# Second layer of a two-layer network on one core: score products on alternating row halves, row norms for four items ahead, and a re-ordered pipeline step

## The chip, the cores and the metric

The kernel runs on one core of a Trainium2 chip. The time is the device time of one execution in microseconds. The time before is the median of 3 runs, 635.54 us (634.65 to 638.98). The profile is of one more execution, of 638.4 us.

## The reference

Sixteen items of 128 rows x 128 columns go through two layers. All is float32.

```python
# layer 0, per item: attention with 16 heads of 8, then a feed-forward of 512 (gelu)
x = x + gate1 * (softmax(QK' / sqrt(8)) V @ Wo + bo)
x = x + gate2 * (gelu(h @ W1 + b1) @ W2 + b2)
# layer 1, per item: attention with 16 heads of 64; q and k are normed per head
h = _ln(x, ln1_g, ln1_b) + shift
q, k, v = split(h @ Wqkv.T)              # 3 x 16 heads x 64
q, k = _ln(q, qn_g, qn_b), _ln(k, kn_g, kn_b)
o = softmax(q k' / 8) v
x = x + o @ Wout.T
# then: gate, top 256 of 2048 rows for each of 8 experts, expert MLPs, scatter-add
```

## The kernel before

Every engine has its own instruction list, written by hand, and waits on counting semaphores (`S["c_..."]` in the second layer). What is written first on an engine runs first, so the order of the calls in each engine's `step1` is the order of work.

The second layer is a software pipeline over the 16 items. `step1(b, ...)` works on four items at once: item m = b+2 in the front (row norm, transpose, projection), n = b+1 in the middle (head norms, transposes of q and k, first scores), b in attention, t = b-1 in the tail (output projection, residual, gate). Steps 0 and 1 are written out, steps 2 to 13 are a hardware loop, steps 14, 15 and 16 are written out with parts missing. This is who does what:

- **PE (TensorE)**: `turn_x1` transposes the normed rows, `project1(m, j)` makes four 512-wide pieces of q and k (three products each), `turn1(n, j)` transposes the normed pieces, `value_proj1` makes v. `scores1(n, g)` makes plain bf16 scores, four heads a group, that serve only to find the row maxima. `scoresT1(b, g)` makes the exact fp32 scores, transposed, four heads a group, and then adds minus the row maximum by one 128x512 bf16 product with `diag`. `values1(b, g)` multiplies the exponentials with v. `turn_o1` and `project_o1` are the tail.
- **DVE (VectorE)**: `stats1`/`norm1` (row norm of the item), `hidden1` (scale and shift, rounded and remainder part, line 1198 to 1203), `keep_h` (a copy, line 1236), `reduce_sq` (sums of squares), `scale_qk` (line 1218), `maxima` (line 1227), `scale_o`, and the tail.
- **ACT (ScalarE)**: `squares` (copy and square of a projected piece), `exps`, `turned`, `copy_v`, `copy_oT`.
- **POOL (GpSimd)**: reciprocal roots as an add and a power: `norm_x1` for the item's rows, `norms(m, j)` for the heads, one for the tail; and `spread_max` (line 1667), which makes `diag` from the maxima.

A head has 64 rows of q and k, so a score product uses one half of PE's rows: even heads rows 0 to 63, odd heads rows 64 to 127. A group g has heads of one parity:

```python
def head1(g, i):
    return 8 * (g // 2) + 2 * i + g % 2
```

Group g of `scoresT1` goes to PSUM bank g%2, group g of `scores1` to bank `SB[g % 2]`, which is 0 or 2; `values1` uses banks 5 and 6, the projections 3 and 4.

Of the kernel before, what the change touches and what calls it, by code (L numbers as in the profile page):

```python
# [16 lines left out]
GH = 4  # L17
# [30 lines left out]
def cond_seq_kernel(nc, x, const, param, w_ada, wqkv0, wo, w1, w2, w_ada1, wqkv1, wout,  # L48
# [9 lines left out]
    with ctx:  # L58
# [84 lines left out]

        sq = sb("sq", [128, 2, 512])
# [112 lines left out]
        SB = (0, 2)  # L257
# [34 lines left out]
        def _(pe):  # L292
# [290 lines left out]
            def scores1(n, g):  # L583
                if g >= 2:
                    pe.wait_ge(S["c_m"], n * NG + g - 1)
                elif later(n):
                    if g == 0:
                        pe.wait_ge(S["c_e"], n * NG - 1)
                    else:
                        pe.wait_ge(S["c_m"], n * NG)  # L590
                pe.wait_ge(S["c_qkT"], n * 4 + 3 + g // 2)
                for i in range(GH):
                    h = head1(g, i)
                    mm = nc.tensor.matmul(PS[:, SB[g % 2], 128 * i:128 * i + 128], hi(QT[rows64(h), h // 2, :]),  # L594
                                          hi(KT[rows64(h), h // 2, :]), start=True, stop=True)
                mm.then_inc(S["c_s"], 1)
# [26 lines left out]
            def step1(b, front1, front2, attn, tail):  # L623
# [5 lines left out]
                if attn:  # L629
                    scoresT1(b, 0)  # L630
                    scoresT1(b, 1)
# [5 lines left out]
                if attn:  # L637
                    scoresT1(b, 2)
# [11 lines left out]
                elif tail:  # L650
                    project_o1(t, 1, 4)
                if front1:
                    project1(m, 2)
                if attn:
                    scoresT1(b, 3)
                if front1:
                    project1(m, 3)
# [14 lines left out]
                if front2:  # L672
                    turn1(n, 3, front1)
                    scores1(n, 0)
                    scores1(n, 1)
                    value_proj1(n, 0)
                    scores1(n, 2)
# [4 lines left out]
                if front2:  # L682
                    value_proj1(n, 1)
                    scores1(n, 3)
# [16 lines left out]
            scores1(0, 0)  # L701
            scores1(0, 1)
            value_proj1(0, 0)
            scores1(0, 2)
            scores1(0, 3)
            value_proj1(0, 1)
# [85 lines left out]
        def _(act):  # L792
# [89 lines left out]
            def step1(b, front1, front2, attn, tail):  # L882
# [24 lines left out]
                if front1:  # L907
                    squares(m, 0)
                if attn:
                    exps(2)  # L910
                if front1:
                    squares(m, 1)
                    squares(m, 2)
                if attn:
                    exps(3)
                if front1:
                    squares(m, 3)
                if front2:
                    turned(n, 0)
                    turned(n, 1)  # L920
                    turned(n, 2)
                    turned(n, 3)
# [877 lines left out]
```

## Time and profile before

| | |
|---|---|
| median of 3 runs | 635.54 us |
| the profiled execution | 638.4 us |
| span of its instructions | 636.6 us |
| PE busy | 553.4 us (87%) |
| DVE busy | 403.0 us (63%) |
| ACT busy | 279.1 us (44%) |
| POOL busy | 337.0 us (53%) |
| mean granted PE clock | 0.939 of full speed |

The profiled execution lies 2.9 us above the median and 1.8 us above its own span. Step 0 of the second layer begins on PE at 216 us, each of the loop's steps takes 20.0 us, and the last tail product of the layer ends at 528 us. Busy time counts overlapping instructions of an engine once; a matmul's recorded duration holds the time in which it drains, so the time from one start to the next says what a product costs in a row of products. An fp32 product is recorded as two instructions, so `x8` on line 521 is four products.

### The profile page before, as it was taken

The page shows a single profiled execution, that of the slowest core. Times are in us where ns is not written, and L with a number is a line of the kernel's source. Part 1 is how long each engine was busy: PE and PEld are TensorE (multiplying, and loading weights), DVE is VectorE, ACT ScalarE, POOL GpSimd, SP SyncE. Part 2 cuts the span into 40 slices and gives each one's busy share as a digit, 9 for nine tenths or more (in the row PEclk, how much of TensorE's full clock was granted, in tenths as well). Part 3 has the DMA queues.
Part 4 walks back from the last instruction along what each step waited for, and adds up shares of the span by engine and source line. Part 5 has one row for each costly group of instructions (what it writes and reads, how often), then busy time and mean ns, then how long its engine had stood idle before and what let it go on. Part 6 is the DMA issues. An engine that isn't in the chain of part 4 may idle for free.

```text
span 636.6 us, 13265 instructions
## 1 busy us (share of the span) xinstructions
PE 553.4 (87%) x4153; PEld 417.0 (66%) x4185; DVE 403.0 (63%) x1064; ACT 279.1 (44%) x508; POOL 337.0 (53%) x400
## 2 busy tenths in 40 slices
PE   3999999999899999999999999999999994428920
PEld 2566666666444678878788787888878883417920
DVE  2465666566776876787767877677866637681410
ACT  1233333333545576555766557655566431003410
POOL 1564455555415786556765567655776220026753
PEclk9999999999999999999999999999999995556975
DMA  8400000000011000000000000000000004001322
GB/s 291 178 2 0 0 0 0 0 0 2 2 59 74 1 1 2 2 0 0 0 0 0 0 0 0 0 0 0 0 0 0 2 2 136 0 12 43 42 21 21
DMA packets 10920, 14.19 MB, mean 22 GB/s; under 512 B 912, under 2 KB 9488, under 8 KB 10512
## 3 DMA queue, kind: packets, MB, share of 16 engines
q1 hardware_dynamic: 8080, 11.72, 5.3%
q0 software_dynamic: 2816, 2.16, 2.5%
q8 instruction: 13, 0.21, 0.1%
q14 instruction: 11, 0.09, 0.1%
HBM read 10.67 MB, written 3.21 MB: 22 GB/s over the span
## 4 chain that ended last, share of the span: by engine, by line
PE 68%; issue 12%; POOL 8%; DVE 7%; DMA 3%; ACT 0%; SPq 0%; DVEq 0%; POOLq 0%; ACTq 0%
PE PS L521 8%; PE PS L307 8%; PE PS L326 8%; PE PS L536 7%; PE PS L546 4%; PE PS L618 3%; PE PS L550 3%; PE PS L547 3%; PE PS L761 3%; PE PS L773 3%; PE PS L337 3%; PE PS L324 2%; PE PS L594 2%; PE PS L724 2%; PE PS L349 2%
## 5 line engine op out<-in xcount | busy, mean ns | idle before, releaser
L1599 POOL TENSOR_TENSOR rq<-sse,mhalf 128x8 f32<-128x8 f32 x64 | 105.2, 1643 | 7.9 <-POOL sse L1595 5.7
L1611 POOL TENSOR_TENSOR Qm<-qT,K 128x512 f32<-128x512 f32 x64 | 65.2, 1041 | 72.2 <-DVE qT L1024 61.0
L521 PE MATMUL PS<-QT,KT 64*128 64x128 f32 x512 | 73.9, 285 | 4.0 <-issue 4.0
L803 ACT ACTIVATE EX<-PS 128x512 f32<-128x512 f32 x64 | 38.3, 598 | 88.8 <-PE PS L326 88.8
L521 PEld LDWEIGHTS PS<-QT,KT 64*128 64x128 f32 x512 | 61.7, 187 | 14.6 <-issue 14.4
L326 PE MATMUL PS<-Qm,kT 128*128 128x512 f32 x128 | 70.4, 632 | 0.0
L1667 POOL TENSOR_TENSOR Qm<-identb,mneg 128x512 bf16<-128x512 bf16 x64 | 66.1, 1055 | 3.9 <-DVE mneg L1227 3.9
L858 ACT ACTIVATE qr<-PS 128x512 f32<-128x512 f32 x64 | 38.5, 602 | 60.2 <-DVE qn L1218 40.3
L536 PE MATMUL PS<-Va,EX 128*128 128x65 f32 x512 | 62.5, 270 | 0.2 <-issue 0.2
L536 PEld LDWEIGHTS PS<-Va,EX 128*128 128x128 f32 x512 | 61.2, 192 | 1.1
L1210 DVE TENSOR_REDUCE ss<-sq 128x8 f32<-128x512 f32 x64 | 43.6, 682 | 21.3 <-ACT sq L861 21.3
L1218 DVE TENSOR_TENSOR qn<-qr,rq 128x512 f32<-128x512 f32 x64 | 55.7, 891 | 1.2 <-issue 0.2
L889 ACT ACTIVATE EX<-PS 128x512 f32<-128x512 f32 x64 | 38.3, 599 | 40.1 <-remote 26.0
L1595 POOL TENSOR_TENSOR sse<-ss,epsT 128x8 f32<-128x8 f32 x64 | 13.3, 208 | 71.2 <-DVE ss L1210 71.2
L1033 DVE TENSOR_REDUCE mneg<-PS 128x4 bf16<-128x512 f32 x64 | 42.6, 685 | 7.8 <-PE PS L349 7.7
L1227 DVE TENSOR_REDUCE mneg<-PS 128x4 bf16<-128x512 f32 x64 | 42.4, 686 | 3.7 <-PE PS L594 1.7
L307 PE MATMUL PS<-K,qn 128*128 128x128 f32 x256 | 38.9, 275 | 2.6 <-ACT sq L861 0.8
L979 ACT ACTIVATE gB<-PS,P 128x256 f32<-128x256 f32 x32 | 13.4, 471 | 62.4 <-PE PS L761 62.3
L1716 POOL DMA_INDIRECT GX<-rows,idx x16 | 15.6, 978 | 44.7 <-DVE idx L1557 40.4
L861 ACT ACTIVATE sq<-PS 128x512 f32<-128x512 f32 x64 | 38.5, 601 | 0.0
L1309 DVE RECIPROCAL rec<-PS 128x4 f32<-128x4 f32 x64 | 11.4, 179 | 41.4 <-PE PS L536 41.4
L1730 POOL DMA_INDIRECT out<-EX,idx x16 | 25.2, 1576 | 18.1 <-DVE EX L1576 7.8
(204 smaller groups left out, 1193.5 us busy)
## 6 DMA issues: line engine op xcount, KB each, us to landing
FC<-in_fc SPq DMA_DIRECT2D x2, 2048.0 KB, 11.2
FC<-in_wqkv SPq DMA_DIRECT2D x1, 1536.0 KB, 9.2
rows<-R SPq DMA_DIRECT2D x1, 1088.0 KB, 5.7
out<-X SPq DMA_DIRECT2D x1, 1024.0 KB, 5.1
X<-in_x SPq DMA_DIRECT2D x1, 896.0 KB, 7.5
W<-in_w SPq DMA_DIRECT2D x2, 256.0 KB, 7.9
Wout<-in_wout SPq DMA_DIRECT2D x1, 512.0 KB, 9.1
B2S<-in_b2s SPq DMA_DIRECT2D x1, 512.0 KB, 10.2
```

The source lines that it names most:

```text
L307: return nc.tensor.transpose(o, i, ident)
L326: mm = nc.tensor.matmul(bank(g % 2), kT[:, :], Qm[:, GH * g:GH * g + GH, :], start=False, stop=True, skip_group_check=True)
L521: nc.tensor.matmul(PS[:, g % 2, 128 * i:128 * i + 128], KT[rows64(h), h // 2, :], QT[rows64(h), h // 2, :], start=(i == 0), stop=False, sk ...
L536: mm = nc.tensor.matmul(PS[:, 5 + g % 2, w * i:w * i + w], EX[:, GH * g + i, :], Va[:, head1(g, i), :], start=True, stop=True)
L858: nc.scalar.activation(qr[:, j, :], bank(4 - j % 2), ACT.Copy).then_inc(S["c_qr"], 1)
L1033: V.tensor_reduce(mneg[:, GH * g:GH * g + GH], bank(2 + g % 2).rearrange("p (h k) -> p h k", h=GH), AX.X, ALU.max, negate=True).then_inc(S ...
L1210: V.tensor_reduce(ss[:, j, :], sq[:, j % 2, :].rearrange("p (h d) -> p h d", d=HD1), AX.X, ALU.add)\
L1218: V.tensor_tensor(qn[:, j, :].rearrange("p (h d) -> p h d", d=HD1), qr[:, j, :].rearrange("p (h d) -> p h d", d=HD1), rq[:, j, :].unsqueez ...
L1227: V.tensor_reduce(mneg[:, GH * g:GH * g + GH], bank(SB[g % 2]).rearrange("p (h k) -> p h k", h=GH), AX.X, ALU.max, negate=True).then_inc(S ...
L1599: Q.tensor_tensor(o, ve, mhalf[:, 0:w], ALU.pow).then_inc(s_out, 1)
L1611: Q.tensor_tensor(Qm[:, GH * g:GH * g + GH, :], qT[:, :].unsqueeze(1).to_broadcast([128, GH, 128]), k("headmask")[:, GH * g:GH * g + GH].u ...
L1667: Q.tensor_tensor(diag[:, GH * g:GH * g + GH, :], identb[:, :].unsqueeze(1).to_broadcast([128, GH, 128]), mneg[:, GH * g:GH * g + GH].unsq ...
```

## The change

Seven things change in the second layer; the first layer's attention and the expert part stay.

1. `scoresT1(b, q)` makes two groups in one call, 2q and 2q+1, taking a head of each in turn, so that neighbouring products use opposite row halves and different banks. The two `diag` products follow. Before, each group was followed by its own.
2. `scores1(n, q)` does the same; its banks are 5 and 2 in place of 0 and 2. So it waits for `scale_o(b, 2)`, and `values1(b, 0)` waits for the third `maxima`.
3. The row statistics are made for four items at once, in the first layer's feed-forward part (`stats1(0)` to `stats1(3)`), with one reciprocal root on POOL for four items. In the loop `stats1` and `norm_x1` are gone.
4. PE's order in a step: the second pair of exact scores stands between `project_o1` and `project1(m, 2)`; `values1(b, 2)` stands ahead of `turn1(n, 0)`; both `value_proj1` stand ahead of the second pair of plain scores.
5. DVE's order: `norm1(m)` first, `hidden1(m)` after two `scale_qk`, both `scale_o(0)` and `scale_o(1)` behind it.
6. ACT's order: `exps(2)` and `exps(3)` together between `squares(m, 1)` and `squares(m, 2)`.
7. Ahead of step 0, DVE waits for all four reciprocal roots.

```diff
-        SB = (0, 2)
+        SB = (5, 2)
@@ TensorE
-            def scoresT1(b, g):
-
-                pe.wait_ge(S["c_m"], b * NG + max(g + 1, 3))
-                if later(b) or g >= 2:
-                    pe.wait_ge(S["c_e"], b * NG + g - 1)
+            def scoresT1(b, q):
+
+                if later(b) or q:
+                    pe.wait_ge(S["c_e"], b * NG + 2 * q)
 
                 for i in range(GH):
-                    h = head1(g, i)
-                    nc.tensor.matmul(PS[:, g % 2, 128 * i:128 * i + 128], KT[rows64(h), h // 2, :],
-                                     QT[rows64(h), h // 2, :], start=(i == 0), stop=False, skip_group_check=True)
-                pe.wait_ge(S["c_dg"], b * NG + g + 1)
-                mm = nc.tensor.matmul(bank(g % 2), onesb[:, :], diag[:, GH * g:GH * g + GH, :], start=False, stop=True,
-                                      skip_group_check=True)
-                mm.then_inc(S["c_sT"], 1)
+                    for g in (2 * q, 2 * q + 1):
+                        h = head1(g, i)
+                        nc.tensor.matmul(PS[:, g % 2, 128 * i:128 * i + 128], KT[rows64(h), h // 2, :],
+                                         QT[rows64(h), h // 2, :], start=(i == 0), stop=False, skip_group_check=True)
+                for g in (2 * q, 2 * q + 1):
+                    pe.wait_ge(S["c_dg"], b * NG + g + 1)
+                    mm = nc.tensor.matmul(bank(g % 2), onesb[:, :], diag[:, GH * g:GH * g + GH, :], start=False,
+                                          stop=True, skip_group_check=True)
+                    mm.then_inc(S["c_sT"], 1)
...
                 if g == 0:
                     pe.wait_ge(S["c_v"], b * 2 + 2)
+                    pe.wait_ge(S["c_m"], b * NG + 3)
...
-            def scores1(n, g):
-                if g >= 2:
-                    pe.wait_ge(S["c_m"], n * NG + g - 1)
+            def scores1(n, q):
+                if q:
+                    pe.wait_ge(S["c_m"], n * NG + 2)
                 elif later(n):
-                    if g == 0:
-                        pe.wait_ge(S["c_e"], n * NG - 1)
-                    else:
-                        pe.wait_ge(S["c_m"], n * NG)
-                pe.wait_ge(S["c_qkT"], n * 4 + 3 + g // 2)
+                    pe.wait_ge(S["c_o"], n * NG - 1)
+                    pe.wait_ge(S["c_m"], n * NG)
+                pe.wait_ge(S["c_qkT"], n * 4 + 3 + q)
...
+                if attn:
+                    scoresT1(b, 1)
                 if front1:
                     project1(m, 2)
-                if attn:
-                    scoresT1(b, 3)
-                if front1:
                     project1(m, 3)
+                if attn:
+                    values1(b, 2)
                 if front2:
                     turn1(n, 0, front1)
-                if attn:
-                    values1(b, 2)
@@ VectorE
+            def stats1(n):
+                dve.wait_ge(S["b_x2"], n + 1)
+                if n:
+                    dve.wait_ge(S["c_mv"], n)
+                for j in range(4):
+                    ins = V.bn_stats(st1[:, j, :], X[:, 4 * n + j, :])
+                ins.then_inc(S["c_st"], 1)
+                dve.wait_ge(S["c_st"], n + 1)
+                for j in range(4):
+                    ins = V.bn_aggr(mv1[:, 4 * n + j, :], st1[:, j, :])
+                ins.then_inc(S["c_mv"], 1)
...
             add_ff(2)
+            stats1(2)
             keep_h(0)
             hidden1(1)
...
             maxima(0, 3)
+            stats1(3)
+            dve.wait_ge(S["c_rs"], NB)
...
+                if front1:
+                    norm1(m)
                 if front2:
                     keep_h(n)
-                if front1:
-                    stats1(m)
-                if front2:
                     scale_qk(n, 0)
                     scale_qk(n, 1)
                 if front1:
-                    norm1(m)
+                    hidden1(m)
+                if attn:
+                    scale_o(0)
+                    scale_o(1)
@@ GpSimd
-                if front1:
-                    norm_x1(m)
                 if attn:
                     spread_max(b, 2)
                     spread_max(b, 3)
```

**PE, the start of step 1** (`K,o` are the tail's transposes, `QT,KT` the exact score products, `Qm,onesb` the product with `diag`, `K,xn` is `turn_x1`). Before:

```order
L307 MATMUL PS<-K,o 128x128 x4
L521 MATMUL PS<-QT,KT 128x128 x4
L524 MATMUL PS<-Qm,onesb 128x512
L521 MATMUL PS<-QT,KT 128x128 x4
L524 MATMUL PS<-Qm,onesb 128x512
L307 MATMUL PS<-K,o 128x128 x4
L521 MATMUL PS<-QT,KT 128x128 x4
L524 MATMUL PS<-Qm,onesb 128x512
L307 MATMUL PS<-K,xn 128x128
L536 MATMUL PS<-Va,EX 128x65 x8
```

After:

```order
L311 MATMUL PS<-K,o 128x128 x4
L525 MATMUL PS<-QT,KT 128x128 x8
L529 MATMUL PS<-Qm,onesb 128x512 x2
L311 MATMUL PS<-K,o 128x128 x4
L311 MATMUL PS<-K,xn 128x128
L542 MATMUL PS<-Va,EX 128x65 x8
```

Eight score products stand in a row, the third group has left this place, and `turn_x1` stands earlier.

**DVE, the start of step 1** (`mneg` are the maxima, `hv` is `keep_h`, `qn` is `scale_qk`, `h` and `hT` are `hidden1`). Before:

```order
L1227 TENSOR_REDUCE mneg<-PS 128x4 x4
L1236 COPY hv<-h 128x256
L1177 BN_STATS st<-X 128x6
L1181 MEMSET tick 1x1
L1182 BN_AGGR mv<-st 128x2
L1218 TENSOR_TENSOR qn<-qr,rq 128x512 x2
L1190 TENSOR_SCALAR xn<-X,mv,rstd 128x128
L1218 TENSOR_TENSOR qn<-qr,rq 128x512
L1198 TENSOR_SCALAR h<-PS,P,shT 128x128
```

After:

```order
L1223 TENSOR_REDUCE mneg<-PS 128x4 x4
L1186 TENSOR_SCALAR xn<-X,mv,rstd 128x128
L1232 COPY hv<-h 128x256
L1214 TENSOR_TENSOR qn<-qr,rq 128x512 x2
L1194 TENSOR_SCALAR h<-PS,P,shT 128x128
```

The row norm stands directly behind the maxima, and one `scale_qk` fewer stands ahead of `hidden1`.

**POOL, from the end of step 0 into step 1** (`Qm` is `spread_max`, `rstd` is `norm_x1`, `sse` and `rq` are `norms`). Before:

```order
L1667 TENSOR_TENSOR Qm<-identb,mneg 128x512 x2
L1595 TENSOR_TENSOR veps<-mv,epsT 128x1
L1599 TENSOR_TENSOR rstd<-veps,mhalf 128x1
L1667 TENSOR_TENSOR Qm<-identb,mneg 128x512 x2
L1595 TENSOR_TENSOR sse<-ss,epsT 128x8
```

After:

```order
L1662 TENSOR_TENSOR Qm<-identb,mneg 128x512 x4
L1590 TENSOR_TENSOR sse<-ss,epsT 128x8
L1594 TENSOR_TENSOR rq<-sse,mhalf 128x8
L1590 TENSOR_TENSOR sse<-ss,epsT 128x8
L1594 TENSOR_TENSOR rq<-sse,mhalf 128x8
```

The four `spread_max` now stand back to back.

## Rows read from the trace of the kernel before

**Rows 1.** The page's groups: line, engine, op, count, busy us, mean ns, idle before.

```profile
L1599 POOL TENSOR_TENSOR rq<-sse,mhalf 128x8 f32<-128x8 f32 x64 | 105.2, 1643 | 7.9 <-POOL sse L1595 5.7
...
L1595 POOL TENSOR_TENSOR sse<-ss,epsT 128x8 f32<-128x8 f32 x64 | 13.3, 208 | 71.2 <-DVE ss L1210 71.2
...
L861 ACT ACTIVATE sq<-PS 128x512 f32<-128x512 f32 x64 | 38.5, 601 | 0.0
```

**Rows 2.** Windows, one step: length, busy PE, PEld, DVE, ACT, POOL, clock.

```profile
384.60:404.60 20.00, 19.65 (x145) 16.30 (x146) 14.94 (x37) 11.92 (x21) 13.07 (x17) 1.00 0.00 0
```

**Rows 3.** Timeline of PE, one step: start us, duration us, line, tiles, count.

```profile
390.58 0.41 PE L594 MATMUL PS<-KT,QT 64*128 64x128 bf16 x8
390.92 0.50 PE L546 MATMUL PS<-WqkvR,hv 128*128 128x512 f32 x1
...
391.49 0.40 PE L550 MATMUL PS<-WqkvR,hv 128*128 128x512 f32 x1
391.82 0.40 PE L594 MATMUL PS<-KT,QT 64*128 64x128 bf16 x4
392.15 0.39 PE L680 MATMUL PS<-P,x3T 128*128 128x8 f32 x2
...
393.60 0.66 PE L307 MATMUL PS<-K,o 128*128 128x128 f32 x4
...
396.91 0.60 PE L307 MATMUL PS<-K,o 128*128 128x128 f32 x4
397.44 1.16 PE L521 MATMUL PS<-QT,KT 64*128 64x128 f32 x8
398.53 0.39 PE L524 MATMUL PS<-Qm,onesb 128*128 128x512 bf16 x1
398.75 0.27 PE L307 MATMUL PS<-K,xn 128*128 128x128 f32 x1
398.86 1.90 PE L536 MATMUL PS<-Va,EX 128*128 128x65 f32 x16
400.57 0.48 PE L546 MATMUL PS<-WqkvR,h 128*128 128x512 f32 x1
...
402.05 1.95 PE L618 MATMUL PS<-Wout,o1T 128*128 128x128 f32 x16
403.75 0.47 PE L546 MATMUL PS<-WqkvR,h 128*128 128x512 f32 x1
```

**Rows 4.** Lines, first layer, column-tiled values: busy us of all, mean ns of one.

```profile
L337 PE MATMUL PS<-EX,Vp 128*32 128x128 f32 x512 | 24.2, 282 | 0.2 <-ACT EX L803 0.2
```

**Rows 5.** Timeline of DVE in the same step, around the row norm.

```profile
396.88 1.06 DVE L1190 TENSOR_SCALAR xn<-X,mv,rstd 128x128 f32 x1
397.86 1.54 DVE L1218 TENSOR_TENSOR qn<-qr,rq 128x512 f32<-128x512 f32 x1
399.33 0.41 DVE L1198 TENSOR_SCALAR h<-PS,P,shT 128x128 fp32r<-128x128 f32 x1
```

**Rows 6.** Timeline of POOL in the same stretch.

```profile
396.74 2.11 POOL L1667 TENSOR_TENSOR Qm<-identb,mneg 128x512 bf16<-128x512 bf16 x2
```

**Rows 7.** Timeline of DVE at the start of step 14.

```profile
492.75 0.69 DVE L1227 TENSOR_REDUCE mneg<-PS 128x4 bf16<-128x512 f32 x1
...
494.81 0.54 DVE L1236 CAST hv<-h 128x256 fp32r<-128x256 f32 x1
495.27 2.73 DVE L1218 TENSOR_TENSOR qn<-qr,rq 128x512 f32<-128x512 f32 x3
```

**Rows 8.** Timeline of POOL at the start of step 14.

```profile
492.17 4.08 POOL L1667 TENSOR_TENSOR Qm<-identb,mneg 128x512 bf16<-128x512 bf16 x4
```

**Rows 9.** Timeline of PE ahead of the second layer: the second item's projection.

```profile
203.26 0.50 PE L546 MATMUL PS<-WqkvR,h 128*128 128x512 f32 x1 [0.75 <-DVE h L1198]
```

**Rows 10.** Timeline of DVE: statistics of four items at once, first layer.

```profile
174.99 0.86 DVE L1131 BATCH_NORM_STATS2 stF<-X 128x6 f32<-128x128 f32 x4
175.88 0.38 DVE L1137 BATCH_NORM_AGGREGATE mvF<-stF 128x2 f32<-128x6 f32 x4
```

More of the change, by code:

```diff
@@ L141, in cond_seq_kernel @@
         fB = sb("fB", [128, 512])
+        st1 = sb("st1", [128, 4, 6])
+        mv1 = sb("mv1", [128, B, 2])
+        veps1 = sb("veps1", [128, B])
+        rstd1 = sb("rstd1", [128, B])
         sq = sb("sq", [128, 2, 512])
@@ L581, in value_proj1 @@
                 split_product(bank(4 - j), hv, 2 * H1 * HD1 + 512 * j).then_inc(S["c_vp"], 1)
-            def scores1(n, g):
-                if g >= 2:
-                    pe.wait_ge(S["c_m"], n * NG + g - 1)
+            def scores1(n, q):
+                if q:
+                    pe.wait_ge(S["c_m"], n * NG + 2)
                 elif later(n):
-                    if g == 0:
-                        pe.wait_ge(S["c_e"], n * NG - 1)
-                    else:
-                        pe.wait_ge(S["c_m"], n * NG)
-                pe.wait_ge(S["c_qkT"], n * 4 + 3 + g // 2)
-                for i in range(GH):
[L593 to L596, printed above, removed]
+                    pe.wait_ge(S["c_o"], n * NG - 1)
+                    pe.wait_ge(S["c_m"], n * NG)
+                pe.wait_ge(S["c_qkT"], n * 4 + 3 + q)
+                for i in range(GH):
+                    for g in (2 * q, 2 * q + 1):
+                        h = head1(g, i)
+                        mm = nc.tensor.matmul(PS[:, SB[g % 2], 128 * i:128 * i + 128], hi(QT[rows64(h), h // 2, :]),
+                                              hi(KT[rows64(h), h // 2, :]), start=True, stop=True)
+                        if i == GH - 1:
+                            mm.then_inc(S["c_s"], 1)
             def turn_o1(t, j, at):
@@ L674, in step1 @@
                     scores1(n, 0)
-                    scores1(n, 1)
                     value_proj1(n, 0)
-                    scores1(n, 2)
+                    value_proj1(n, 1)
                 if tail:
@@ L682, in step1 @@
                 if front2:
-                    value_proj1(n, 1)
-                    scores1(n, 3)
+                    scores1(n, 1)
             turn_x1(0)
@@ L701, in _ @@
             scores1(0, 0)
+            value_proj1(0, 0)
+            value_proj1(0, 1)
             scores1(0, 1)
[L703 to L706, printed above, removed]
             pe.wait_ge(S["b_x2"], NB)
@@ L908, in step1 @@
                     squares(m, 0)
+                    squares(m, 1)
                 if attn:
                     exps(2)
-                if front1:
-                    squares(m, 1)
-                    squares(m, 2)
-                if attn:
                     exps(3)
                 if front1:
+                    squares(m, 2)
                     squares(m, 3)
@@ L926, in step1 @@
                 if front2:
+                    turned(n, 1)
+                    turned(n, 2)
+                    turned(n, 3)
                     copy_v(n, 0)
@@ L1276, in _ @@
             add_ff(1)
+            norm1(1)
             stats1(1)
-            norm1(1)
             reduce_sq(0, 0)
@@ L1316, in scale_o @@
                                     ALU.mult).then_inc(S["c_o"], 1)
-                if front2:
-                    keep_h(n)
-                if front1:
-                    stats1(m)
-                if front2:
-                    scale_qk(n, 0)
-                    scale_qk(n, 1)
                 if front1:
@@ L1327, in step1 @@
                 if front2:
-                    scale_qk(n, 2)
+                    keep_h(n)
+                    scale_qk(n, 0)
+                    scale_qk(n, 1)
                 if front1:
@@ L1332, in step1 @@
                     scale_o(0)
+                    scale_o(1)
+                if front2:
+                    scale_qk(n, 2)
+                if front1:
+                    reduce_sq(m, 0)
                 if front2:
@@ L1343, in step1 @@
                     V.tensor_tensor(x3[:, :], PS[:, 7 if attn else 4, 0:128], X[:, t, :], ALU.add).then_inc(S["c_x3"], 1)
-                if front1:
-                    reduce_sq(m, 1)
-                if attn:
-                    scale_o(1)
                 if tail:
@@ L1652, in _, with norm_x1 @@
             rsqrt_ff(3)
-            def norm_x1(m):
-                rsqrt(rstd[:, 0:1], veps[:, 0:1], mv[:, 0, 1:2], 1, S["c_mv"], S["c_ve"], S["c_rs"], m * 1,
-                      used=(S["c_xn"], m * 1) if later(m) else (S["a_xn"], B))
+            def norm_x1(n):
+                w = slice(4 * n, 4 * n + 4)
+                rsqrt(rstd1[:, w], veps1[:, w], mv1[:, w, 1], 4, S["c_mv"], S["c_ve"], S["c_rs"], n)
             def norms(m, j):
@@ L1695, in _ @@
                     norms(m, j)
+                if m == 0:
+                    norm_x1(2)
             pool.wait_ge(S["a_sT"], B * NG)
@@ L1698, in _ @@
             spread_max(0, 1)
+            norm_x1(3)
             step1(0, True, True, True, False)
```

29 lines of the change are left out of this document (6 added, 23 removed).

## The prediction, made before the changed kernel ran

> **What bounds the kernel now.** I read the windows first. A step of the second layer lasts 20.00 us, in which PE is busy 19.65, DVE 14.94, POOL 13.07 and ACT 11.92, at a granted clock of 1.00 [rows 2]. There is no slack on PE to speak of, so the next view is the timeline of PE, read from one start to the next, since durations hold the drain. It gives the price of each block in the row of products [rows 3]. PE is the bound of steps 0 to 15, some 310 of the 637 us. What the change does outside them is small, so the forecast is: what PE's row loses, minus the waits that appear once PE is faster.
>
> **Exact scores in pairs.** A group of four costs 1.09 us from its first product to the one with `diag` (397.44 to 398.53), then 0.22 for that one (to 398.75), and 0.10 ahead of it: four transposes and that gap take 396.91 to 397.44, 0.53, and the four alone some 0.43 (16 recorded instructions of that size take 402.05 to 403.75, 0.106 each) [rows 3]. That makes 1.41 a group and 5.64 a step. In the new order eight products stand on alternating halves. If the halves work side by side, a pair costs 0.10 + 1.09 + 2 x 0.22 = 1.63, and a step 3.26. **Saved: 2.38 us a step.**
>
> Do they work side by side? In the trace of before they already do for bf16: `scores1` groups 0 and 1 stand next to each other, of opposite parity, and their eight products take 390.58 to 390.92, 0.34, while the four of one group alone take 391.82 to 392.15, 0.33 [rows 3]. For fp32 the nearest row is of column tiles: 512 records on disjoint tiles were busy 24.2 us in all, 0.047 each, with a mean duration of 0.282 [rows 4], against 0.106 for the full-size fp32 products above. So disjoint tiles overlap in fp32 too, and I take full overlap. The bounds are full overlap (saving 2.38) and none: then the second group's products add 0.89 to each pair (1.09 less the 0.20 around it), a pair costs 2.52, and the saving is 0.60.
>
> The Trainium skill, TensorE: Matmul & The Clock Gate, section Part 3: Packing small matmuls, gives 3.07x for four row tiles, which is 77% of the ideal. By that figure, as an estimate, a pair would cost some 0.27 more and a step save 1.8. Its size for two fp32 halves is not in this trace.
>
> **Plain scores in pairs.** Group 2 alone costs 0.42 (the product at 391.49 takes 0.24 in a row, then to 392.15) [rows 3], and group 3 the same; the new pair costs what the old pair does, 0.44. **Saved: 0.42 us a step.** The new bank 5 adds waits on `scale_o(b, 2)` and on the third `maxima`; both are over a microsecond old when PE comes to them in my layout, so they cost nothing; if `maxima` is late by more, `values1(b, 0)` pays one to one.
>
> PE's row is then 20.0 - 2.8 = **17.2 us** a step.
>
> **Row norm.** `stats1` leaves DVE and `norm_x1` leaves POOL. Neither bounds, so that gives nothing directly. What it does is to let the four `spread_max` stand back to back on POOL. Before, two of them meet `norm1` and a `scale_qk`: 1.06 us and 1.54 us [rows 5], beside `spread_max` from 396.74 to 398.85 [rows 6]. The `scale_qk` that meet none take some 0.68: three take 2.73 with 0.85 of it lost to the last of four `spread_max` [rows 7, 8]. So each meeting costs DVE 0.6 to 0.85.
>
> The Trainium skill, SBUF — State Buffer, section Who interferes with whom, says that a DVE operation with two SBUF inputs and a GpSimd one that reads SBUF exclude each other, and the later one blocks fully. The trace agrees (1.54 against 0.68), and the rule speaks against packing four of them ahead of `scale_qk`.
>
> **A wait that takes the place.** `project1(m, 0)` needs `hidden1(m)`. Count from the step's first transpose (t = 0, 393.60 in the old one). PE comes to it at 0.43 + 1.63 + 0.43 + 0.11 + 1.71 (values, 398.86 to 400.57) = 4.3, before at 400.57, 7.0 [rows 3]. On DVE stand ahead of it: two `maxima` and the tail's scale, `norm1`, `keep_h`, two `scale_qk`. The nearest measured stretch is step 14 of before, where the four `spread_max` are back to back (492.17 to 496.25) [rows 8]: from the start of `maxima` 2 at 492.75 to the end of the second `scale_qk`, 495.27 + 2.73 - 0.60 = 497.40, is 4.65 [rows 7]. With `norm1` unhindered, some 0.30, and the first of `hidden1`, 0.41 [rows 5], and a start at 0.1, that is 5.45. A layout by hand, in which `norm1` slips between two `spread_max`, gives 5.2. **PE waits 0.9 us** a step. Bounds: nothing, if nothing meets on the port (5.45 less 1.7), and 1.8 if one more meets.
>
> A second, smaller one: `squares(m, 2)` and `(m, 3)` now stand behind both late `exps`. Two `squares` are four ACT operations of 0.60 [rows 1], some 2.0 in a row; `turn1(n, 1)` needs the second, and ahead of it PE has only `values1(b, 2)` and five transposes, 1.4 us. With the copy of the turned piece behind it PE loses **0.5 us**. Bounds 0.2 and 0.9.
>
> So a step takes 17.2 + 0.9 + 0.5 = **18.6 us**, 1.4 less than before.
>
> **POOL.** Its own sum falls to four `norms` of 1.64 + 0.21 [rows 1] and some 0.15 between, four `spread_max` of 1.0 and the tail's root of 0.8: 12.8 us. The ring through it is project(m, 2), squares 1.3, reduce 0.75, then norms 2, tail, norms 3, two spreads, 6.8 in all, then the second `diag` product and PE's row up to project(m, 2) again, 8.0: 16.9, with the 0.9 wait 17.8. It is covered by 0.8 us.
>
> **Around the loop.** Ahead of it, four statistics at once take 0.86 + 0.38, from 174.99 to 176.18 in a row, 1.2 [rows 10]. `stats1(2)` stands ahead of `hidden1(1)`, for which PE already waits at 203.26 [rows 9], so that 1.2 is lost whole. `stats1(3)` and the wait for its root (about 2.7 in all) stand ahead of step 0's `norm1`; they eat that step's gain but for 0.4. Step 14 has no front, so neither wait but 0.3 of the second: gain 2.5. Step 15 has only the exact scores, and waits 0.6 for the late `exps`: gain 1.8.
>
> **The sum.** 13 steps x 1.4 = 18.2; + 2.5 + 1.8 + 0.4 - 1.2 = 21.7 us. The profiled execution of 638.4 would become 616.7; the median of the runs shown is 2.9 lower, 635.5, and becomes **613.8, say 614 us**.
>
> **Rivals.**
>
> - *The waits don't form.* DVE's chain gets through unhindered and PE keeps its 2.8 us. For: DVE has 5 us free in each step. Against: step 14 shows the chain slowed. 13 x 2.8 + 2.8 + 2.4 + 2.8 - 1.2 = 43 us: 592.
> - *Half an overlap in fp32.* Each pair costs 0.45 more; the first pair's part is taken out of the wait for `hidden1`, the second's is lost: 0.45 x 14 = 6: 620. For: no row shows row halves in fp32. Against: column tiles overlap in fp32 [rows 4], and row halves do in bf16 [rows 3].
> - *No overlap in fp32.* PE's row is 19.0, the first wait vanishes, the second stays: gain 0.5 x 13 + 0.5 = 7 in all: 628. The change would then not do what it is said to.
> - *POOL becomes the bound.* The ring has 0.8 of cover. If scale_qk or reduce work on the shared port holds up two of POOL's operations by 0.68 each, it reads 19.2 to 19.3; gain 0.7 x 13 + 4 = 13: 622.
> - *Slower: the same ring, with all four spreads held up.* A `scale_qk` of 0.68 that gets in ahead of each of the four adds 2.7 to 17.8: 20.5 or 20.6, 0.6 over the old step: 13 x 0.6, and with nothing gained at either end and 1.2 lost ahead, less 4 for steps 14 and 15: about 640. It decides from 2.2 us of hold-up on. Against it: in step 14 the four spreads took 4.08, 1.0 each, with three `scale_qk` waiting beside them [rows 8].
>
> **Chances.** The forecast (18.6 a step, 606 to 621 by the bounds of its two waits) 0.50; waits don't form 0.14; half an overlap 0.08; none 0.09; POOL 0.13; slower 0.06. The range of 8 in 10 takes in the forecast, half an overlap, POOL and most of the two beside them: **594 to 628**. A measurement of this kernel can tell about 1% (6.4 us) from no change. Faster by more than that: all but the slower case and half of no overlap, 0.89; within 1%: 0.05; slower: 0.06.
>
> **What would show it.** In the profile after: the eight products of a pair within 1.1 us of one another (2.0 if the halves take turns); a step of 18.6 (17.2 without waits, 20 if nothing is gained); an idle time of PE ahead of the first product of `project1` put down to DVE's `h`, near 0.9, and some 0.5 ahead of `turn1`, put down to ACT; the `norm1` or `keep_h` stretched beside `spread_max`; POOL idle between the spreads and the first `norms` by 3 us or more. I am wrong in the mechanism if PE waits for `diag` or for `xn` instead, and wrong in the start if step 0 begins later than 218.

## Result and profile after the change

| | before | after |
|---|---|---|
| median of the runs | 635.5 us (634.65 to 638.98) | 618.7 us (616.18 to 621.68) |
| profiled execution, its span | 638.4, 636.6 | 621.7, 619.9 |
| steady step | 20.00 | 18.51 |

The ratio is 0.971, 95% interval 0.9675 to 0.9752. The forecast was 614, range 594 to 628: the time lies inside, 4.7 us above the number. In the profiled executions the gain is 16.7 us where the sum said 21.7.

The timeline of PE after, in one steady step (columns as in [rows 3]; `x16` are the records of eight fp32 products, where before `x8` were those of four):

```profile
387.45 1.16 PE L525 MATMUL PS<-QT,KT 64*128 64x128 f32 x16
388.54 0.60 PE L529 MATMUL PS<-Qm,onesb 128*128 128x512 bf16 x2
388.98 0.60 PE L311 MATMUL PS<-K,o 128*128 128x128 f32 x4
389.46 0.33 PE L311 MATMUL PS<-K,xn 128*128 128x128 f32 x1
389.96 2.00 PE L542 MATMUL PS<-Va,EX 128*128 128x65 f32 x16 [0.17 <-issue]
392.03 0.50 PE L552 MATMUL PS<-WqkvR,h 128*128 128x512 f32 x1
392.37 0.40 PE L553 MATMUL PS<-WqkvL,h 128*128 128x512 f32 x1
392.60 0.51 PE L556 MATMUL PS<-WqkvR,h 128*128 128x512 f32 x1
392.95 0.39 PE L552 MATMUL PS<-WqkvR,h 128*128 128x512 f32 x1
...
399.73 0.27 PE L311 MATMUL PS<-K,x 128*128 128x128 f32 x1
400.22 1.38 PE L311 MATMUL PS<-K,qn 128*128 128x128 f32 x8 [0.21 <-ACT sq L859]
401.43 1.00 PE L542 MATMUL PS<-Va,EX 128*128 128x65 f32 x8
```

A pair takes 387.45 to 388.98, 1.53, with eight products in 1.09: the time of four in [rows 3]. The page agrees: the line was busy 73.9 us over the 512 records before, and 38.1 over the same 512 after:

```profile
L521 PE MATMUL PS<-QT,KT 64*128 64x128 f32 x512 | 73.9, 285 | 4.0 <-issue 4.0
...
L525 PE MATMUL PS<-QT,KT 64*128 64x128 f32 x512 | 38.1, 289 | 0.0
```

PE's waits are read from start to start, since the brackets count only time beyond the modelled ends. The first value product comes 0.50 behind a transpose that costs 0.11: **0.39**, for the first exponential (the bracket says issue; in the combination below the same wait is put down to ACT's `EX`). The values then take 2.07 to 392.03 where they took 1.71 in [rows 3]: **0.36**, mostly for the rounded part of `h`, and 0.12 more ahead of the projection's third product, for the remainder of `h`. `turn1(n, 1)` starts 0.49 behind a 0.11 transpose: **0.38**, for the squares. The eight transposes from 400.22 take 1.21 where 0.96 is usual (0.87 and a gap of 0.1): 0.25, for the first turned piece. In all 1.50, so PE's own row is 17.0.

DVE and POOL in the same stretch, two timelines, the counterpart of [rows 5, 6]:

```profile
388.84 0.48 DVE L1186 TENSOR_SCALAR xn<-X,mv,rstd 128x128 f32 x1
389.24 1.14 DVE L1232 CAST hv<-h 128x256 fp32r<-128x256 f32 x1
390.30 1.28 DVE L1214 TENSOR_TENSOR qn<-qr,rq 128x512 f32<-128x512 f32 x2
```

```profile
386.19 4.04 POOL L1662 TENSOR_TENSOR Qm<-identb,mneg 128x512 bf16<-128x512 bf16 x4
395.20 0.58 POOL L1590 TENSOR_TENSOR sse<-ss,epsT 128x8 f32<-128x8 f32 x1 [4.97 <-DVE ss L1206]
```

The spreads stand back to back, the copy of `h` is stretched to 1.14 beside the last of them, and the scalings run free, 0.64 each. POOL then sits idle for 5 us.

**By place.** First exact product of a step in the two traces, before and then after (the steps in order: 0, 1, 2, 14, 15):

```profile
215.98 1.13 PE L521 MATMUL PS<-QT,KT 64*128 64x128 f32 x8
...
234.24 1.16 PE L521 MATMUL PS<-QT,KT 64*128 64x128 f32 x8
...
254.24 1.16 PE L521 MATMUL PS<-QT,KT 64*128 64x128 f32 x8
...
494.15 1.16 PE L521 MATMUL PS<-QT,KT 64*128 64x128 f32 x8
...
511.03 1.16 PE L521 MATMUL PS<-QT,KT 64*128 64x128 f32 x8
```

```profile
218.14 1.16 PE L525 MATMUL PS<-QT,KT 64*128 64x128 f32 x16
...
240.04 1.16 PE L525 MATMUL PS<-QT,KT 64*128 64x128 f32 x16
...
257.96 1.16 PE L525 MATMUL PS<-QT,KT 64*128 64x128 f32 x16
...
479.95 1.16 PE L525 MATMUL PS<-QT,KT 64*128 64x128 f32 x16
...
495.43 1.16 PE L525 MATMUL PS<-QT,KT 64*128 64x128 f32 x16
```

| place | forecast | measured |
|---|---|---|
| up to step 0 | 1.2 lost | 2.2 lost |
| step 0 | 0.4 gained | 3.6 **lost** |
| steps 1 to 13 | 18.2 gained | 20.0 gained (2.1 and 12 x 1.49) |
| step 14 | 2.5 | 1.4 |
| step 15 and the rest | 1.8 | 1.1 |

**Step 0.** DVE, POOL and PE around its row norm, three timelines of the kernel after:

```profile
219.34 0.86 DVE L1176 BATCH_NORM_STATS2 st<-X 128x6 f32<-128x128 f32 x4
...
222.01 1.05 DVE L1186 TENSOR_SCALAR xn<-X,mv,rstd 128x128 f32<-128x128 f32 x1 [1.40 <-POOL rstd L1594]
```

```profile
220.97 1.01 POOL L1594 TENSOR_TENSOR rstd<-veps,mhalf 128x4 f32<-128x4 f32 x1
```

```profile
223.12 0.33 PE L311 MATMUL PS<-K,xn 128*128 128x128 f32 x1 [3.28 <-DVE xn L1186]
...
227.58 0.63 PE L553 MATMUL PS<-WqkvL,h 128*128 128x512 f32 x1
228.01 0.63 PE L556 MATMUL PS<-WqkvR,h 128*128 128x512 f32 x1
228.57 2.08 PE L525 MATMUL PS<-QT,KT 64*128 64x128 f32 x16
```

Four aggregations of 0.38 in all follow the statistics. PE stands idle for 3.28 us, and behind it everything takes longer: 0.43 from product to product where the steady step has 0.23, and 2.0 for a pair's products instead of 1.09. The windows say why (length, busy PE, PEld, DVE, ACT, POOL, then the granted clock), after:

```profile
204.00:208.00 4.00, 3.06 (x6) 1.85 (x7) 2.82 (x10) 1.08 (x2) 1.88 (x3) 0.57 0.02 4
...
223.10:231.00 7.90, 7.57 (x41) 5.80 (x42) 6.76 (x14) 2.17 (x4) 2.53 (x3) 0.61 0.00 0
```

In the kernel before both stretches have 1.00. The two levels are 2.4 GHz (1.00) and 1.2 (0.50); 0.61 means mostly the lower one. The Trainium skill, TensorE: Matmul & The Clock Gate, section Part 1: The HAM clock gate, names these two levels and an idle PE as what brings the lower one; the trace agrees, 0.61 behind 3.28 us of idle time. A single long wait is not needed, as the experiments on the start show.

### The profile page after: what moved, and what is told of

The parts are those of the page before. It is cut to its first block, busy times and chain, and to the rows that moved or that the text cites. A ratio compares the mean times of both kernels' runs of the same rounds, so it can differ in the third digit from the quotient of the medians.

```text
span 619.9 us, 13135 instructions
## 1 busy us (share of the span) xinstructions
PE 527.4 (85%) x4185; PEld 392.1 (63%) x4185; DVE 392.0 (63%) x1048; ACT 273.2 (44%) x508; POOL 330.2 (53%) x376
## 4 chain that ended last, share of the span: by engine, by line
PE 65%; issue 12%; DVE 7%; POOL 6%; ACT 6%; DMA 3%; SPq 0%; ACTq 0%; DVEq 0%; POOLq 0%
PE PS L311 9%; PE PS L330 8%; PE PS L542 6%; PE PS L525 5%; PE PS L624 4%; PE PS L552 4%; ACT qr L856 3%; PE PS L556 3%; PE PS L759 3%; PE PS L771 3%; PE PS L341 3%; PE PS L553 3%; PE PS L328 2%; PE PS L722 2%; PE PS L529 2%
## 5 line engine op out<-in xcount | busy, mean ns | idle before, releaser
L801 ACT ACTIVATE EX<-PS 128x512 f32<-128x512 f32 x64 | 38.2, 597 | 88.8 <-PE PS L330 88.8
L1662 POOL TENSOR_TENSOR Qm<-identb,mneg 128x512 bf16<-128x512 bf16 x64 | 64.7, 1042 | 6.3 <-DVE mneg L1223 6.3
L542 PE MATMUL PS<-Va,EX 128*128 128x65 f32 x512 | 64.3, 274 | 3.1 <-issue 2.1
L1590 POOL TENSOR_TENSOR sse<-ss,epsT 128x8 f32<-128x8 f32 x64 | 18.8, 294 | 81.8 <-DVE ss L1206 81.8
L887 ACT ACTIVATE EX<-PS 128x512 f32<-128x512 f32 x64 | 34.7, 595 | 47.2 <-PE PS L529 47.2
L1214 DVE TENSOR_TENSOR qn<-qr,rq 128x512 f32<-128x512 f32 x64 | 43.0, 693 | 0.0
L525 PE MATMUL PS<-QT,KT 64*128 64x128 f32 x512 | 38.1, 289 | 0.0
L552 PE MATMUL PS<-WqkvR,h 128*128 128x512 f32 x64 | 33.6, 525 | 3.3 <-DVE h L1194 2.4
L311 PEld LDWEIGHTS PS<-K,qn 128*128 128x128 f32 x256 | 28.0, 145 | 12.9 <-issue 7.4
L525 PEld LDWEIGHTS PS<-QT,KT 64*128 64x128 f32 x512 | 31.9, 191 | 5.2 <-issue 3.2
```

The lines of the kernel that those rows point to most:

```text
L311: return nc.tensor.transpose(o, i, ident)
L542: mm = nc.tensor.matmul(PS[:, 5 + g % 2, w * i:w * i + w], EX[:, GH * g + i, :], Va[:, head1(g, i), :], start=True, stop=True)
L552: nc.tensor.matmul(o, h[:, 0, :], WqkvR[:, w], start=True, stop=False)
L1214: V.tensor_tensor(qn[:, j, :].rearrange("p (h d) -> p h d", d=HD1), qr[:, j, :].rearrange("p (h d) -> p h d", d=HD1), rq[:, j, :].unsqueez ...
L1662: Q.tensor_tensor(diag[:, GH * g:GH * g + GH, :], identb[:, :].unsqueeze(1).to_broadcast([128, GH, 128]), mneg[:, GH * g:GH * g + GH].unsq ...
```

## Experiments

Steps are taken from first exact product to first exact product. The steady step of before is 20.00, of after 18.51.

**Does it take alternation, or only neighbourhood?** Three orders of the same products. First, four and four:

```diff
-                for i in range(GH):
-                    for g in (2 * q, 2 * q + 1):
+                for g in (2 * q, 2 * q + 1):
+                    for i in range(GH):
```

> Exact scores of a pair in the order of four of the one half, four of the other, then the two products with the maxima. Theory A (adjacency is enough, as for the plain scores in the kernel before, 0.34 us for eight): the eight products still take 1.1 us and the step stays at 18.5. Theory B (only alternation overlaps the four-pass fp32 products): the eight take 2.0 us, 0.9 more a pair; the first pair's part is partly taken out of PE's waits of 0.65 behind it, so the step is 19.7 to 20.2 and the kernel about level with before (0.995 to 1.00).

Second, two and two:

```diff
-                for i in range(GH):
-                    for g in (2 * q, 2 * q + 1):
+                for i, g in [(i, g) for a in (0, 2) for g in (2 * q, 2 * q + 1) for i in (a, a + 1)]:
```

> The changed kernel with the exact scores of a pair in the order two of the one half, two of the other, two, two. In strict alternation the pair's products take 1.09 us, with four and four 1.64, the second half's first product starting 0.55 us after the first half's. Theory (PE starts a product of the free half as soon as it comes up in the queue, and looks a short way past those that wait for the busy half): the second half starts at most 0.3 late and the eight take 1.1 to 1.4 us; step 18.5 to 18.9. Rival (any break in the alternation loses the overlap as four and four does): 1.6 us or more, step 19.2.

Third, the old order, each group closed by its product with `diag`:

```diff
                 for g in (2 * q, 2 * q + 1):
+                    for i in range(GH):
...
                     pe.wait_ge(S["c_dg"], b * NG + g + 1)
```

> The changed kernel, with the exact scores of each pair in the old order within it: four products, the one with the maxima, four products of the other half, its one with the maxima. Theory (the overlap of the pairs is what the change earns): a pair costs about 1.2 us more, 2.4 a step; the waits of 0.65 behind the first pair vanish in part, so the step is 20.2 to 20.9 and the kernel at 1.00 to 1.02 of before. Rival (the new order of work or the norm statistics earn the gain): the step stays under 19.5 and the kernel under 0.985.

| order | products of a pair | pair | steady step | ratio to before |
|---|---|---|---|---|
| alternating | 1.09 | 1.53 | 18.51 | 0.971 [0.9675, 0.9752] |
| two and two | 1.20 | 1.63 | 18.60 | 0.974 [0.9708, 0.978] |
| four and four | 1.65 | 2.08 | 19.20 | 0.993 [0.9907, 0.9958] |
| one after another | 2 x 1.09 | 2.72 | 19.83 | 1.005 [1.0027, 1.0071] |

Here are the PE timelines of a pair in two and two, four and four, one after another. The pair ends where the transposes `o` start:

```profile
389.78 1.26 PE L525 MATMUL PS<-QT,KT 64*128 64x128 f32 x16
391.20 0.38 PE L529 MATMUL PS<-Qm,onesb 128*128 128x512 bf16 x1 [0.16 <-issue]
391.41 0.60 PE L311 MATMUL PS<-K,o 128*128 128x128 f32 x4
```

```profile
392.86 1.71 PE L525 MATMUL PS<-QT,KT 64*128 64x128 f32 x16
394.73 0.38 PE L529 MATMUL PS<-Qm,onesb 128*128 128x512 bf16 x1 [0.16 <-POOL Qm L1662]
394.94 0.60 PE L311 MATMUL PS<-K,o 128*128 128x128 f32 x4
```

```profile
418.94 1.16 PE L525 MATMUL PS<-QT,KT 64*128 64x128 f32 x8
420.35 1.16 PE L525 MATMUL PS<-QT,KT 64*128 64x128 f32 x8 [0.25 <-issue]
...
421.66 0.60 PE L311 MATMUL PS<-K,o 128*128 128x128 f32 x4
```

In each of these, the first of the two `diag` products has no record: in two and two and in four and four it would start 0.22 ahead of the one shown, in one after another 1.09 behind the first group's first product. Windows over the exact products alone show how four and four overlaps: in thirds of its 1.65 us there are 4, 10 and 7 records, against 8 and 12 in the halves of the alternating 1.09 (a record across an edge counts twice).

```profile
392.85:393.40 0.55, 0.54 (x4) 1.00 0.00 0
393.40:393.95 0.55, 0.55 (x10) 1.00 0.00 0
393.95:394.50 0.55, 0.55 (x7) 1.00 0.00 0
```

```profile
387.44:387.99 0.55, 0.54 (x8) 1.00 0.00 0
387.99:388.54 0.55, 0.55 (x12) 1.00 0.00 0
```

So in four and four the first half works alone for the first third, and the second half for the last. Theory A (neighbourhood is enough) and theory B (no overlap without alternation) both fall, and in two and two the theory of its forecast holds (1.20 for 1.1 to 1.4, a step of 18.60 for 18.5 to 18.9): it is a matter of how far apart the two halves stand in the queue. The Trainium skill, TensorE: Matmul & The Clock Gate, section Part 3: Packing small matmuls, says that weight loads of another row group are pulled forward out of a window of 64, and that the products themselves start and end in the order of the queue. By strict order the second half could start only when the first half's last record has started; here it starts some 0.55 us behind the first half's first, with three of the first half's eight records still to come (read from the spacing of the starts, as a record does not name its half). So its products are not held to that order here, and yet four products of one half do hold up the other, by 0.55 a pair. What limits it was not tested.

The last line of the table shows what the pairs are worth: with them taken apart and all the rest of the change in place, the steady step is 19.83, so 1.32 of the 1.49 gained a step are theirs and 0.17 are left for the rest. The kernel as a whole is then no faster than before, because this 0.17 does not pay for the start: step 0 takes 24.6 for 18.3. The pair's price falls by 1.19, 2.38 a step, as the sum had it; 1.06 of these do not reach the step, since waits that the longer row had covered come up. The forecast of this run, 20.2 to 20.9, had put the cover at less.

**The pair alone.** The kernel before with one edit, its first two groups paired:

```diff
-                    scoresT1(b, 0)
-                    scoresT1(b, 1)
+                    scoresT1_pair(b)
```

> The kernel before with one edit: the first two groups of exact scores, which stood next to each other already, on alternating halves with their two products of the maxima behind them. The rest of the change (second pair, paired plain scores, norms, orders) is left out. Theory (overlap alone): one pair saves 1.2 us of PE's row, the step falls from 20.0 to 18.8, the kernel to about 0.970, as far as the whole change gets. Rival (the waits behind it eat it: the step needs its exponentials and the hidden layer at the same times as before): the step stays above 19.4, the kernel above 0.98.

Measured 629.9 us, 0.986 [0.9831, 0.9894], step 19.53: 0.47 of the 1.19 are kept. Step 0 gives none of it: 20.7 for 18.3, at the lower clock for part of it. PE's timeline of a steady step shows where most of the rest went, to ACT's exponential and to the third spread, which POOL's root of the row norm holds up:

```profile
394.78 1.13 PE L521 MATMUL PS<-QT,KT 64*128 64x128 f32 x8 [0.21 <-ACT EX L903]
396.16 0.39 PE L524 MATMUL PS<-Qm,onesb 128*128 128x512 bf16 x1 [0.26 <-POOL Qm L1681]
```

The rival held here. The rest of the change earns 0.17 a step alone, and with it two pairs earn 1.32, 0.66 each, against 0.47 for the one pair in the old order. The old order with both pairs was not run.

**The norms alone.** The kernel before with the statistics of four items at once, all else as it was:

```diff
-                if front1:
-                    stats1(m)
...
+            stats1(3)
+            dve.wait_ge(S["c_rs"], NB)
```

> The kernel before with the norm statistics of four items at once and nothing else of the change: PE's, ACT's and the rest of DVE's order stay. Theory (the statistics are what makes the start late, and give nothing in a step that PE bounds): steps stay at 20.0, step 0 begins 2 us later than in the kernel before and is 3 us or more longer, with a drop of the granted clock behind the wait; the kernel is slower, 1.005 to 1.01 of before. Rival (the start was late because of the pairs): start and kernel as before, 1.00.

Measured 646.5 us, 1.015 [1.0114, 1.0185]; in the profiled execution (642.8) the step is 20.02 and step 0 takes 23.2 instead of 18.3, with a granted clock of 0.58 from 223.1 to 231. The norms give nothing in a step that PE bounds and cost the start, which is not a matter of the pairs. The forecast was 1.005 to 1.01 and step 0 beginning 2 us late; it begins 0.6 late, at 216.6. The statistics cost 1.3 here too (13.36 from `hidden1(0)` to `hidden1(1)`, 12.03 before), but the clock stays at 1.00 ahead of step 0, and the whole trace stands 0.7 earlier from `hidden1(0)` on. The median lies 3.8 us above the profiled execution: the other four have a mean granted clock of 0.931 or 0.932, the profiled one 0.937. Where they lost it is open.

**The start.** First the last statistics and their root moved into step 0's free slot, then also `stats1(2)` behind `hidden1(1)`:

```diff
             maxima(0, 3)
-            stats1(3)
-            dve.wait_ge(S["c_rs"], NB)
...
+                if front1 and not tail:
+                    stats1(3)
```

> The statistics of the last four items and their root are moved out of the way of step 0's row norm, into DVE's and POOL's free slot of step 0. My theory (the start was mis-sized: PE stands 3.8 us for the norm and then runs at half clock): the idle time of PE ahead of step 0's turn of x falls from 3.8 to about 1 us, the granted clock stays at 1.00 behind it, step 0 goes from 21.3 to 17.5 to 18.5 us, the whole kernel gains 3 to 4 us on the changed one (ratio to before about 0.966). Rival (step 0 is long because of the pairs' new waits for banks and maxima): step 0 stays above 20 and the idle time turns up elsewhere.

> As the run before, and the statistics of items 8 to 11 stand behind the hidden layer of item 1 instead of ahead of it. Theory: PE's idle time at 202 to 205 falls from 2.9 to the 1.6 of the kernel before, no drop of the granted clock behind it, step 0 begins near 216 to 216.5 instead of 218.1; 1.5 to 2.2 us more than the run before. Rival (the 2.2 us come from something else in that stretch): step 0 still begins at about 218.

Measured 616.1 us, 0.966 [0.9625, 0.9695], and 615.6 us, 0.966 [0.9622, 0.9689]. Step 0 takes 17.87 in the first, as forecast, and PE's bracket ahead of `xn` falls from 3.28 to 0.37. The clock, which was to stay at 1.00, did not: in step 0 only two waits stand ahead of its fall, 0.5 ahead of `xn` and 0.7 ahead of the projection (from start to start), and still part of the step runs at the lower level (the window, columns as above):

```profile
223.10:231.00 7.90, 7.54 (x48) 5.74 (x48) 6.13 (x19) 6.28 (x12) 5.33 (x6) 0.83 0.00 0
```

In the second, step 0 begins at 214.9 instead of 217.4, but takes 19.89: DVE now comes to `hidden1(2)` behind two scalings held up by the spreads, and PE waits 1.28 for it, with a clock of 0.67 from 218 to 223.1. So both moves do what they were made for at their own place. What the second gave was taken back by the next wait, and of its forecast, 1.5 to 2.2 us more than the first, 0.5 came.

**The clock.** The changed kernel with 14 products that nobody reads, to keep PE busy during the wait of step 0:

```diff
+                if front1 and not tail:
+                    for i in range(14):
+                        nc.tensor.matmul(bank(7), onesb[:, :], hi(WqkvR[:, 0:512]), start=True, stop=True)
                 if front1:
                     turn_x1(m)
```

> The changed kernel with 14 products of 512 columns into an unused bank ahead of the turn of x in step 0, so that PE is busy during most of the same wait. Theory (the clock is part of the loss): the wait for the norm ends at the same time, near 223.1, but the granted clock of the 8 us behind it is 1.00 instead of 0.61, and step 0 ends 2 to 3 us earlier. Rival (the clock costs nothing, since DVE and ACT set the pace there): step 0 stays at 21 to 21.6 us. If the filler is too long or itself slow, it shows as PE busy past 223.1.

```profile
218.86 3.33 PE L644 MATMUL PS<-WqkvR,onesb 128*128 128x512 bf16 x14
222.31 0.33 PE L311 MATMUL PS<-K,xn 128*128 128x128 f32 x1
```

The wait ends where it did, 5.0 us into the step; the granted clock behind it is 1.00 for 0.61, and step 0 takes 19.41 for 21.90. That is 2.5 us of pure clock, of which step 1 gives 0.6 back (18.53 for 17.92). In time: 618.2 us, 0.970 [0.9646, 0.9748], too close to the changed kernel's 618.7 to tell the two apart by their times; what the clock costs rests on the two traces.

**The waits inside the step.** `hidden1` ahead of the first two scalings:

```diff
+                if front1:
+                    hidden1(m)
                 if front2:
                     scale_qk(n, 0)
                     scale_qk(n, 1)
-                if front1:
-                    hidden1(m)
```

> The changed kernel with DVE's hidden layer ahead of the first two scalings of q instead of behind them. Theory (the scalings hold the hidden layer up, and PE pays): PE's idle time ahead of the first product of the projection, some 0.36 with the one ahead of its third, goes; step 18.1 to 18.2, and 0.4 to 1.2 us in step 0 besides; kernel at 0.962 to 0.966. Rival (it is the row norm and the copy of h beside the four spreads that make it late, or PE then waits elsewhere): step stays at 18.4 to 18.5.

Measured 614.0 us, 0.964 [0.9591, 0.9684], step 18.11. PE's timeline has the projection 1.80 behind the values, and no gap ahead of its third product:

```profile
383.22 1.99 PE L542 MATMUL PS<-Va,EX 128*128 128x65 f32 x16
385.02 0.48 PE L552 MATMUL PS<-WqkvR,h 128*128 128x512 f32 x1
```

The theory holds: 0.40 of the 0.48 came back. The other 0.09 stays inside the values, so `hidden1` was not its cause. Step 0 takes 20.05 for 21.90, more than forecast; its clock in the window from 223.1 is 0.79 for 0.61.

**Together.** With all of that, and the last group of values put ahead of `turn1(n, 1)` on PE:

```diff
+                    values1(b, 3)
                 if front2:
                     turn1(n, 1, front1)
                     turn1(n, 2, front1)
-                    values1(b, 3)
```

> The changed kernel with the statistics of items 8 to 15 moved out of the way of items 1 and 2, the hidden layer ahead of the first two scalings, and on PE the last group of values ahead of the second turn of q, where it stands in the wait for the squares. Theory: the start gives 4 to 5 us, each step 0.35 for the hidden layer and 0.4 for the squares: steps of 17.7 to 17.8, 604 to 607 us in all, 0.95 of before. Rival (the ring through POOL or the exponentials takes over, since PE's row is 17.2): steps of 18.1 or more, 610.

Measured 609.7 us, 0.956 [0.9523, 0.9589]. Step 0 takes 15.76, but the steady step 18.23: the wait moved from the squares to the turned piece (0.53), and POOL, with the root of four items ahead of its last norm, made step 1 long (19.6):

```profile
233.83 0.39 PE L529 MATMUL PS<-Qm,onesb 128*128 128x512 bf16 x1 [2.18 <-POOL Qm L1663]
```

The two last kernels put the values back and POOL's root into its gap of 5 us; the second also puts `exps(3)` behind the first turned piece:

> As the combination before, with two differences: the order of the values on PE is the changed kernel's own again, and the statistics of the last four items stand in the gap that POOL and DVE have in step 0 between the late spreads and the first norms, instead of ahead of the last norm. Theory (POOL's root of four items, put ahead of its last norm, made the spreads of step 1 late by 2.2 us): step 0 and step 1 together fall from 35.4 to 33.5 to 34 us, and the steady step from 18.23 to 18.10: 604 to 606 us, 0.949 of before. Rival (the long step 1 is of another cause): the two steps stay at 35 or more, 608.

> The run before with the last exponential of a step on ACT behind the first turned piece, instead of ahead of the last two squares. Theory (PE waits 0.4 for the squares and 0.25 for the first turned piece because both stand behind two exponentials, of which only one is needed by then): both waits go, and the last group of values waits under 0.2 instead: step 17.5 to 17.7, the kernel 6 us faster than the run before. Rival (the wait only moves to the last group of values, or POOL's ring is reached): step 18.0 or more.

```diff
                 if attn:
                     exps(2)
-                    exps(3)
...
                     turned(n, 0)
+                if attn:
+                    exps(3)
```

609.9 us, 0.958 [0.9546, 0.9615], step 18.10; and 611.9 us, 0.960 [0.9563, 0.9636], step 18.15. Steps 0 and 1 together still take 35.1: the first two spreads of step 1 are each 0.6 late for PE, and the forecast of 33.5 to 34 failed and its rival held, though the wait of 2.18 is gone and step 1 falls to 18.9. All three kernels missed their forecasts of the kernel's time. In the last one the waits ahead of `turn1` shrink and come back ahead of the values. Its rival held. A step of 18.1, 1.1 above PE's row, outlasted four orders of the work; what ring sets it stays open. The best kernels are the two at 609.7 and 609.9, 9 us under the changed one.

## Why the prediction was right, and where not

- **Bound and sum.** PE is the bound, and its row is 17.0 (forecast 17.2). Right.
- **Exact scores in pairs.** Full overlap, 2.38 a step: shown by the same kernel with the pairs taken apart, 1.19 a pair. The half-overlap rival (0.45 more a pair) did not occur with alternation: 1.09 for eight products. The 0.27 more a pair that the prediction estimated from the 3.07x of the Trainium skill (TensorE: Matmul & The Clock Gate, section Part 3: Packing small matmuls) did not occur either; that figure is for four row tiles. Half an overlap did occur, at 0.55 a pair, with four and four; a prediction from neighbourhood alone, such as I drew from the plain scores [rows 3], would have missed that.
- **Waits in the step.** Forecast 0.9 for `hidden1` and 0.5 for the squares, 1.4 in all; measured 0.48, 0.63 (the squares and the turned piece behind them), and 0.39 for the first exponential, which I had not named: 1.50. The step came out at 18.5 for 18.6, and this is only in part luck. The projection starts 5.1 us into the step (386.89 to 392.03) where the working had 5.2, so the time at which `hidden1` is done was right; the exponential's 0.39 was taken out of the wait for it, and the three waits up to the projection's third product make 0.87 for 0.9. The wait for the squares was 0.1 too low and PE's row 0.2 too high, and these two cancel. The 0.39 follows from the pair: the first `diag` product comes as long after the step's first as before, but between it and the values stood two more groups of exact scores, and now only the second `diag` product and five transposes, 0.8 us (0.22 and five of 0.11), for an exponential.
- **Row norm.** Spreads back to back, the copy stretched, POOL idle for 5 us: as told. The first of the two scalings, which the working had beside the last spread as in step 14, came behind it (0.64 each). No gain of its own: shown by the norms alone, 20.02.
- **POOL as the bound** and the slower rival did not occur: the step is 18.5 where they had 19.2 and more. The ring showed once, in step 1 of the combination, where POOL was given 1.2 us more at the wrong place.
- **The start: the term that was mis-sized.** I gave 1.2 lost ahead and 0.4 gained in step 0, together 0.8 lost; measured 5.8. "Wrong in the start if step 0 begins later than 218": it began at 218.14. Of the 2.2 ahead of it, the statistics are 1.3 (from `hidden1(0)` to `hidden1(1)` 13.36, before 12.03; 12.06 with the statistics moved). Clock adds 1.2: in three other kernels with the same code there but a granted clock of 1.00, the stretch from `hidden1(1)` to step 0 takes 12.5, here 13.7. The new order there gives 0.7 back (13.2 before), and the whole trace stands 0.3 later from `hidden1(0)` on. In step 0 the 2.7 of statistics and root were counted, but set against that step's whole gain; they stand ahead of `xn`, so that PE waits 3.3 with nothing to fill it. And the row's prices held at 2.4 GHz only: the filler puts 2.5 us on the clock. A fall of the clock was in neither the sum nor a rival.
- **Steps 14 and 15.** 2.5 and 1.8 forecast, 1.4 and 1.1 measured. In both PE waits 0.47 for the third exponential, ahead of `values1(b, 2)`; in step 14 also 0.42 for the turned piece. I had put 0.6 on step 15 but only 0.3 on step 14.

The steady steps gave 1.8 more than forecast, the two ends 6.8 less: that is the 5.0 by which the sum was off.

## What to carry to other kernels

Two products on different row halves run side by side if they alternate in the queue; here groups of four in fp32 gave half of it, and a full-height product between the groups left none. Then look for what stood in the shadow of the products: an overlap shortens the row at once, and the exponential, the norm or the copy behind it comes late. Work made ahead for several items saves nothing on an engine with slack and costs at the start, where a product row with waits in it may also lose half its clock for a while (here some 3 to 10 us, behind single waits of 0.7 to 3.3); put it where the engine waits anyway.

## What the runs showed of the hardware

- Eight fp32 products of 64 rows on alternating halves take 1.09 us, as four on one half; two and two 1.20, four and four 1.65.
- The same code, with the same 2.05 us of PE idle ahead of item 1's projection, left the granted clock of 204 to 208 at 1.00 in four kernels' traces and at 0.54 to 0.67 in four others. So one profile can show a loss in a stretch that another execution of the same code does not have.
- In step 0 the granted clock also fell in kernels with short waits only: behind 0.5 and 0.7 with the last statistics moved, and behind a longest wait of 1.0 with one pair in the old kernel, where the kernel before, without the pair, stayed at 1.00.
- The `fp32r` copy of 256 columns takes 0.28 alone and 1.14 beside POOL's spread, and POOL's `sse` 0.58 for 0.20 beside a scaling.
